# Two-layer tower on one core: loads without a barrier, token and four-head attention scores by pairs of heads on 64-row tiles

## Chip, core and metric

One core of one Trainium2 chip runs the whole kernel in one launch. The metric is the device time of a run in microseconds, from the runs' own clock. The profiled execution is one more run, recorded by the hardware profiler; its span is the time from its first to its last recorded work. Engines: PE is TensorE (PEld its weight loads), DVE is VectorE, ACT is ScalarE, POOL is GpSimd, SP is SyncE, which here only starts DMAs.

## The reference, cut to what matters

A batch of 8 sequences of 256 token ids goes through a tower of width 64. All arithmetic is float32.

```python
h = emb[x] + POS_ENC                                   # (8, 256, 64)
for l in range(4):                                     # "token layers": 8 heads of 8
    q, k, v = per-head projections of h with wq[l], wk[l], wv[l]
    w = softmax(q @ k.T / sqrt(8))                     # no mask
    h = layernorm(h + concat(w @ v) @ wo[l] + bo[l]) * gamma[l] + beta[l]
    h = layernorm(h + relu(h @ w1[l] + b1[l]) @ w2[l] + b2[l]) * gamma[l] + beta[l]
h = h + attention(layernorm(h))     # 8 heads of 64, causal, keys against queries
h = h + ffn_block(layernorm(h))     # rmsnorm, 4 heads of 16 on 2 key heads, rotary, causal;
                                    # then rmsnorm and 8 experts of 170 (silu), best 2
h = h + one_head(layernorm(h))      # one head of 64
h = h + experts(layernorm(h))       # 8 experts of 128 (gelu), best 2
```

## The kernel before

**Chains and passes.** A sequence is one chain's work: 256 tokens as two tiles of 128. `CHAINS = 4` chains run interleaved and `PASSES = 2` passes cover the 8 sequences. Each chain owns its SBUF tiles and two PSUM banks, the two halves of `both[c]`; `by_turns` names these banks as `(bt, bs)`. Each engine has one program per chain (`pe_chain`, `act_chain`, `dve_chain`, `pool_chain`, `sp_chain`), a Python generator that yields between steps. `in_turns` weaves the four into one instruction stream by a string of digits in `TURNS`: each digit lets that chain issue its next step. The order on each engine is therefore fixed when the program is built. Between engines and between dependent instructions stand semaphores, one set per chain, with counts kept by `Counts`; an engine that waits holds up all chains behind it.

**Head.** A first block of the program loads everything: SP starts `ids`, then the packed weights (lines 427 to 432), GpSimd gathers the 16 tiles of token rows by indirect DMA (L439), VectorE clears tiles (L447 to L460), and after all loads it folds the eight-head layer's weights: it centres three of them (L464), TensorE multiplies them per head (L505) into chain 0's banks, and VectorE copies them out (L483) and makes bf16 copies of constants (L466 to L478). ScalarE makes the mask pieces (L492, L495). A second block with the chains starts when all engines are done with the first.

**Token layer.** In each layer of each chain q and k are split into bf16 parts so that float32 products come out of bf16 matmuls: 6 parts of 8 values and three more rows make 51 rows of a slot of 64 (`SLOT`), and two heads lie one over the other in 128 rows. L540 turns them (`turn_pairs`). ScalarE copies the turned k into `kT` in two halves (L939): `kT` has a place for each of the 8 heads with its own 64 rows filled and the other 64 zero, cleared once per sequence by VectorE (L1186). The queries are copied by VectorE (L1210, `qTa`) and, after the maxima are added as rows, by ScalarE (L945, `qTb`). Scores are made twice. L566 makes them row by row of queries, one head per bank (256 keys for each of two query tiles: 512 columns), and VectorE takes the row maxima (L1214). L580 makes them turned with the maximum subtracted, one head per bank, and ScalarE takes the exponential (L951). The banks alternate from head to head: while one is read, the next head's scores go into the other. L591 multiplies with v on 32-column tiles, and projections, layer norms and the hidden layer follow (L600, L531, L615, L622; VectorE L1121 to L1158; GpSimd computes the reciprocal roots, L1457 and L1458).

**Later layers.** The eight-head layer already works by pairs on 64-row tiles: its scores (L681, L695) put two heads side by side in the two row halves of the array and in the two banks, its masks are added by `masked_halves` (L661), and maxima (L1258, L1260) and exponentials (L983) are taken over both banks. The four-head layer works one head at a time: each head's keys lie in 32 of 128 rows of a place in `k4T`, scores are two float32 matmuls (L667, L668 or L673, L674) and a bf16 mask matmul over the whole array (`masked`, L654); maxima are L1315 and L1316, exponentials L1005.

## Time and profile before

| | us |
|---|---|
| device time, three runs: median (lowest, highest) | 910.35 (909.39, 911.7) |
| device time of the profiled execution | 910.14 |
| its span | 908.2 |

| engine | busy us | share of the span | instructions |
|---|---|---|---|
| TensorE matmuls | 799.7 | 88% | 7208 |
| VectorE | 663.2 | 73% | 2460 |
| ScalarE | 538.1 | 59% | 1206 |
| GpSimd | 209.2 | 23% | 533 |

Mean granted clock of TensorE: 0.968 of full speed. Float32 matmuls and weight loads show as two instructions each, so the instruction counts of float32 lines are twice the number of calls. Busy time is the time in which at least one instruction of the engine or of the group runs; where instructions overlap, it is less than their number times the mean duration. A matmul's shown end includes its way through the array, while the next may start before it.

### The profile page before, as it was taken

The page shows a single profiled execution, that of the slowest core. Times are in us where ns is not written, and L with a number is a line of the kernel's source. Part 1 is how long each engine was busy: PE and PEld are TensorE (multiplying, and loading weights), DVE is VectorE, ACT ScalarE, POOL GpSimd, SP SyncE. Part 2 cuts the span into 40 slices and gives each one's busy share as a digit, 9 for nine tenths or more (in the row PEclk, how much of TensorE's full clock was granted, in tenths as well). Part 3 has the DMA queues.
Part 4 walks back from the last instruction along what each step waited for, and adds up shares of the span by engine and source line. Part 5 has one row for each costly group of instructions (what it writes and reads, how often), then busy time and mean ns, then how long its engine had stood idle before and what let it go on. Part 6 is the DMA issues. An engine that isn't in the chain of part 4 may idle for free.

```text
span 908.2 us, 19345 instructions
## 1 busy us (share of the span) xinstructions
PE 799.7 (88%) x7208; PEld 573.3 (63%) x7208; DVE 663.2 (73%) x2460; ACT 538.1 (59%) x1206; POOL 209.2 (23%) x533
## 2 busy tenths in 40 slices
PE   1589899989999999899699989898899999989986
PEld 1357566666668886566455666666657888756653
DVE  5696969879676767747779588987868676676573
ACT  2387787868633335534668778786873423654464
POOL 6212223222312211102401222213232121110220
PEclk9999999999999999899899999999999999979969
DMA  6000000000000000000000000000000000000000
GB/s 201 3 1 2 1 1 2 1 1 2 1 2 2 2 1 1 1 2 1 4 4 8 1 2 1 2 1 2 1 2 2 2 2 1 1 1 1 1 1 12
DMA packets 3551, 6.41 MB, mean 7 GB/s; under 512 B 2777, under 2 KB 2921, under 8 KB 3201
## 3 DMA queue, kind: packets, MB, share of 16 engines
q1 hardware_dynamic: 2946, 4.67, 1.7%
q8 instruction: 56, 0.92, 0.4%
q0 software_dynamic: 512, 0.53, 0.3%
q14 instruction: 37, 0.30, 0.1%
HBM read 4.59 MB, written 0.52 MB: 6 GB/s over the span
## 4 chain that ended last, share of the span: by engine, by line
PE 57%; DVE 22%; ACT 12%; issue 4%; POOL 2%; DVEq 0%; ACTq 0%; POOLq 0%
PE both L591 6%; DVE nm L1214 5%; PE both L531 4%; ACT pr L951 4%; PE both L566 4%; PE both L785 4%; PE both L816 3%; PE both L540 3%; PE both L615 3%; PE both L524 3%; PE both L580 3%; PE both L681 2%; PE both L695 2%; ACT rT L939 2%; PE both L846 2%
## 5 line engine op out<-in xcount | busy, mean ns | idle before, releaser
L1214 DVE TENSOR_REDUCE nm<-both 128x2 f32<-128x512 f32 x256 | 168.0, 681 | 22.9 <-PE both L566 22.2
L951 ACT ACTIVATE pr<-both 128x512 f32<-128x512 f32 x256 | 142.5, 610 | 10.6 <-PE both L580 9.3
L566 PE MATMUL both<-rT 128*128 128x256 bf16 x512 | 93.7, 279 | 13.6 <-DVE nm L1214 5.7
L580 PE MATMUL both<-rT 128*128 128x256 bf16 x512 | 91.4, 274 | 10.1 <-ACT pr L951 6.6
L1457 POOL TENSOR_SCALAR var<-mv 128x2 f32<-128x2 f32 x104 | 23.0, 221 | 319.5 <-DVE mv L1126 187.2
L1458 POOL TENSOR_TENSOR rstd<-var,minus_half 128x2 f32<-128x2 f32 x120 | 84.7, 707 | 9.4
L531 PE MATMUL both<-resident,hT 128*128 128x64 f32 (+3 forms) x416 | 76.7, 308 | 6.0 <-ACT hT L917 4.8
L531 PEld LDWEIGHTS both<-resident,hT 128*128 128x128 f32 x416 | 62.8, 204 | 18.4 <-ACT hT L917 7.3
L917 ACT COPY hT<-both 64x256 f32<-64x256 f32 x120 | 44.0, 372 | 48.6 <-PE both L524 47.7
L566 PEld LDWEIGHTS both<-rT 128*128 128x128 bf16 x512 | 41.9, 100 | 47.1 <-DVE nm L1214 20.0
L939 ACT COPY rT<-both 64x1024 bf16<-64x1024 bf16 x64 | 64.3, 1005 | 10.1 <-PE both L540 8.9
L580 PEld LDWEIGHTS both<-rT 128*128 128x128 bf16 x512 | 40.6, 98 | 39.6 <-ACT pr L951 27.5
L591 PE MATMUL both<-pr,v 128*32 128x256 f32 x1024 | 64.4, 383 | 0.7 <-ACT pr L951 0.4
L540 PE MATMUL both<-eye_b,vb 128*128 128x128 bf16 x768 | 58.3, 226 | 7.2 <-POOL vb L1483 5.2
L540 PEld LDWEIGHTS both<-eye_b,vb 128*128 128x128 bf16 x768 | 49.4, 102 | 17.1 <-POOL vb L1483 6.6
L1396 DVE TENSOR_TENSOR pr<-pr,both 128x512 f32<-128x512 f32 x48 | 32.2, 683 | 28.4 <-ACT pr L1037 27.9
L983 ACT ACTIVATE pr<-both 128x768 f32<-128x768 f32 x32 | 25.9, 811 | 43.4 <-PE both L661 43.1
L1037 ACT ACTIVATE pr<-both 128x512 f32<-128x512 f32 x48 | 28.4, 597 | 29.3 <-PE both L818 17.4
L591 PEld LDWEIGHTS both<-pr,v 128*32 128x32 f32 x1024 | 29.4, 109 | 24.0 <-issue 7.9
L930 ACT CAST vb<-both 128x192 bf16<-128x192 f32 x128 | 31.6, 337 | 19.2 <-PE both L531 18.7
L816 PE MATMUL both<-hT,resident 64*128 64x256 f32 x128 | 38.8, 441 | 3.2 <-DVE pr L1390 1.7
L785 PE MATMUL both<-pr,resident 128*64 128x256 f32 x320 | 39.1, 391 | 1.7 <-DVE pr L1407 1.5
(243 smaller groups left out, 2066.9 us busy)
## 6 DMA issues: line engine op xcount, KB each, us to landing
resident<-packed SPq DMA_DIRECT2D x1, 2728.0 KB
resident<-packed SPq DMA_DIRECT2D x1, 621.6 KB
pr<-packed SPq DMA_DIRECT2D x1, 512.0 KB
out<-s SPq DMA_DIRECT2D x8, 64.0 KB, 1.7
tokens<-table,ids POOLq DMA_INDIRECT x16
rT<-nmT SPq DMA_DIRECT2D x16, 4.0 KB
rT<-nmT SPq DMA_DIRECT2D x8, 1.0 KB
pr<-packed SPq DMA_DIRECT2D x1, 102.0 KB
```

Source lines behind the costliest of these rows:

```text
L531: last = pe.matmul(dst[:, t * n:(t + 1) * n], lhs[:, t * P:(t + 1) * P], rhs, start=True, stop=True)
L540: last = pe.transpose(d[:, q, t * P:(t + 1) * P], src[:, h0:h0 + 2, :].rearrange("p a b -> p (a b)"), eye_b[:])
L566: last = pe.matmul(by_turns[n % 2][:, t * S:(t + 1) * S], qTa[c][:, n // 2, t * P:(t + 1) * P], kT[c][:, n // 2, n % 2, :], start=True, st ...
L580: last = pe.matmul(by_turns[n % 2][:, t * S:(t + 1) * S], kT[c][:, n // 2, n % 2, t * P:(t + 1) * P], qTb[c][:, n // 2, :], start=True, st ...
L591: last = pe.matmul(by_turns[half][32 * j:32 * j + 32, 0:S], v8[c][:, t, 4 * half + j, :], pr[c][:, 4 * half + j, t * S:(t + 1) * S], start ...
L785: return pe.matmul(bs[D * half:D * half + D, 0:S], w(name, k * D, (k + 1) * D), tile, start=(k < 2), stop=(k >= n - 2 and last_of), tile_p ...
L816: up1 = pe.matmul(bs[:, cols], w("moe_up", j * P, (j + 1) * P)[0:D], hT[c][0:D, :], start=True, stop=True, tile_position=(0, 0))
L917: eng.copy(dst[c][0:D, :], src[0:D, 0:S]).then_inc(sig[name][c], 1)
L939: eng.copy(kT[c][SLOT * a:SLOT * (a + 1), :, a, :], bs.bitcast(BF16)[SLOT * a:SLOT * (a + 1), :].rearrange("p (q s) -> p q s", q=PAIRS)).t ...
L951: eng.activation(pr[c][:, n, :], by_turns[n % 2][:], ACT.Exp, scale=TOK_HD ** -0.5).then_inc(sig["exp"][c], 1)
L1214: dve.tensor_reduce(nm[c][:].rearrange("p (t h) -> p t h", t=TILES)[:, :, n], by_turns[n % 2][:].rearrange("p (t s) -> p t s", t=TILES), X ...
L1458: pool.tensor_tensor(rstd[c][:], var[c][:], minus_half[:], ALU.pow).then_inc(sig["rstd"][c], 1)
```

## The change

Four parts.

1. **Head.** The first block is gone. SP starts the loads in `sp_chain` of chain 0: `ids` and the first 256 columns (`eye`, `enc`) of the 128-row weights, then, after a VectorE clear, the q/k/v weights and the two tensors that the folding needs, then the other 65-row weights, then the rest. Waits on these loads stand where each is first used. GpSimd gathers a chain's two tiles of rows at the start of its own program, and those of the second pass before the norm that follows the token layers. The clears and constants are two generators in `dve_chain`: `clear_first` in front of chain 0, `fold_weights` in front of chain 3 (whose tiles now hold the weights to fold), with TensorE's fold in front of chain 3's program. ScalarE makes the masks in front of chain 3's second layer.
2. **Token layers.** `kT` has 64 rows per head, two heads in 128 rows, without zeros: one copy, no clear. Scores take four matmuls on two 64-row tiles, one head of the pair into each bank. Maxima and exponentials are taken over both banks (1024 columns) for each pair. A chain's next scores wait until both are read.
3. **Four-head layer.** The same with two pairs of heads and `masked_halves`; the full-array mask `later_b` is gone.
4. **Order.** `TURNS` is new for every engine.

```diff
-                for n in range(TOK_HEADS):
-                    if n < 2:
-                        wait("kT")
-                    else:
-                        pe.wait_ge(sig["max"][c], cnt.now("max") + n - 1)
+                wait("kT")
+                for q in range(PAIRS):
+                    if q:
+                        wait("max")
                     for t in range(TILES):
-                        last = pe.matmul(by_turns[n % 2][:, t * S:(t + 1) * S], qTa[c][:, n // 2, t * P:(t + 1) * P],
-                                         kT[c][:, n // 2, n % 2, :], start=True, stop=True)
+                        for dst, r in halves:
+                            last = pe.matmul(dst[:, t * S:(t + 1) * S], qTa[c][r, q, t * P:(t + 1) * P], kT[c][r, q, :],
+                                             start=True, stop=True, tile_position=(r.start, 0))
                     last.then_inc(sig["scores"][c], 1)
                     yield
...
+                for q in range(PAIRS):
+                    if q:
+                        wait("exp")
                     for t in range(TILES):
-                        last = pe.matmul(by_turns[n % 2][:, t * S:(t + 1) * S], kT[c][:, n // 2, n % 2, t * P:(t + 1) * P],
-                                         qTb[c][:, n // 2, :], start=True, stop=True)
+                        for dst, r in halves:
+                            last = pe.matmul(dst[:, t * S:(t + 1) * S], kT[c][r, q, t * P:(t + 1) * P], qTb[c][r, q, :],
+                                             start=True, stop=True, tile_position=(r.start, 0))
                     last.then_inc(sig["scores"][c], 1)
                     yield
...
-            for n in range(GQA_HEADS):
-                if n >= 2:
-                    pe.wait_ge(sig["max"][c], cnt.now("max") + n - 1)
-                causal_natural(by_turns[n % 2], lambda t: q4T[c][:, t * P:(t + 1) * P],
-                               lambda a, b: k4T[c][:, n, a:b]).then_inc(sig["scores"][c], 1)
-                yield
+            for m in range(GQA_PAIRS):
+                if m:
+                    yield
+                    wait("max")
+                for t, cols, n in ((0, slice(0, P), P), (1, slice(P, P + S), S)):
+                    for dst, r in halves:
+                        pe.matmul(dst[:, cols], q4T[c][r, t * P:(t + 1) * P], k4T[c][r, m, 0:n], start=(t == 0), stop=False,
+                                  tile_position=(r.start, 0), skip_group_check=True)
+                masked_halves(0).then_inc(sig["scores"][c], 1)
...
-                for a in range(2):
-                    eng.copy(kT[c][SLOT * a:SLOT * (a + 1), :, a, :],
-                             bs.bitcast(BF16)[SLOT * a:SLOT * (a + 1), :].rearrange("p (q s) -> p q s", q=PAIRS)
-                             ).then_inc(sig["kT"][c], 1)
+                eng.copy(kT[c][:].rearrange("p q s -> p (q s)"), bs.bitcast(BF16)).then_inc(sig["kT"][c], 1)
...
-                    eng.activation(pr[c][:, n, :], by_turns[n % 2][:], ACT.Exp, scale=TOK_HD ** -0.5).then_inc(sig["exp"][c], 1)
+                    eng.activation(pr[c][:, 2 * q:2 * q + 2, :], both[c][:], ACT.Exp, scale=TOK_HD ** -0.5).then_inc(sig["exp"][c], 1)
...
-                    dve.tensor_reduce(nm[c][:].rearrange("p (t h) -> p t h", t=TILES)[:, :, n],
-                                      by_turns[n % 2][:].rearrange("p (t s) -> p t s", t=TILES), X_AXIS, ALU.max, negate=True
+                    dve.tensor_reduce(nm[c][:].rearrange("p (t q a) -> p a t q", t=TILES, a=2)[:, :, :, q],
+                                      both[c][:].rearrange("p a (t s) -> p a t s", t=TILES), X_AXIS, ALU.max, negate=True
...
-                eng.activation(pr[c][:, n, 0:CAUSAL], (bs, bt)[n % 2][:, 0:CAUSAL], ACT.Exp, scale=GQA_HD ** -0.5
+                eng.activation(pr[c][:, m:GQA_HEADS:GQA_PAIRS, 0:CAUSAL], both[c][:, :, 0:CAUSAL], ACT.Exp, scale=GQA_HD ** -0.5
...
-            dve.memset(kT[c], 0.0).then_inc(sig["clear_k"][c], 1)
...
+            def clear_first():
+
+                dve.memset(W[VS][D:P, 0:n_qkv], 0.0).then_inc(made_dve, 1)
+                dve.memset(W[VS][D:P, n_qkv:], 0.0).then_inc(made_dve, 1)
+                yield
+                dve.memset(minus_half[:], -0.5).then_inc(made_dve, 1)
+                for k in range(CHAINS):
+                    dve.memset(hT[k][D:P], 0.0).then_inc(made_dve, 1)
+                dve.wait_ge(made_dve, 3 + CHAINS)
+                for k in range(CHAINS):
+                    dve.memset(hT[k][D:VS, :], 1.0).then_inc(made_dve, 1)
+                    dve.memset(v8[k][:, :, :, TOK_HD + 1:32], 0.0).then_inc(made_dve, 1)
+                    dve.memset(v8[k][:, :, :, TOK_HD:TOK_HD + 1], 1.0).then_inc(made_dve, 1)
+                yield
+                dve.wait_ge(eye_loaded, 16)
+                dve.tensor_copy(eye_b[:], eye).then_inc(made_dve, 1)
+                yield
+
+            def fold_weights():
+
+                dve.wait_ge(made_dve, MADE_FIRST)
+                dve.wait_ge(fold_loaded, 32)
+                for k, name in enumerate(("att_k", "att_q", "att_vi")):
+                    m = w(name).rearrange("p (n e) -> p n e", e=D)
+                    dve.tensor_tensor(fold[:, k], m, m[:, :, D - 1:D].to_broadcast([D, ATT_HEADS, D]), ALU.subtract
+                                      ).then_inc(made_dve, 1)
+                yield
...
+                for k, dst in enumerate((att_g, att_v)):
+                    dve.wait_ge(folded_pe, k + 1)
+                    dve.tensor_copy(dst[:], by_turns[k][:].rearrange("p (n e) -> p n e", n=ATT_HEADS)).then_inc(made_dve, 1)
+                    yield
+                dve.wait_ge(made_dve, MADE_FOLD)
+
+            if g == 0 and c == 0:
+                yield from clear_first()
+            if g == 0 and c == CHAINS - 1:
+                yield from fold_weights()
...
+            if g == 0:
+                pool.wait_ge(ids_loaded, 16)
+                yield from gather(0)
...
+            if g == 0:
+                pool.wait_ge(made_dve, MADE_DVE)
+            if g + 1 < PASSES:
+                yield from gather(g + 1)
...
+            if g == 0 and c == 0:
+                sp.dma_start(ids[:], x).then_inc(ids_loaded, 16)
+                sp.dma_start(W[P][:, 0:n_eye], packed[P][:, 0:n_eye]).then_inc(eye_loaded, 16)
+                yield
+                sp.wait_ge(made_dve, 1)
+                sp.dma_start(W[VS][0:VS, 0:n_qkv], packed[VS][:, 0:n_qkv]).then_inc(qkv_loaded, 16)
+                for parts in (D, GATE_ROWS):
+                    sp.dma_start(W[parts], packed[parts]).then_inc(fold_loaded, 16)
+                yield
+                sp.wait_ge(made_dve, 2)
+                sp.dma_start(W[VS][0:VS, n_qkv:], packed[VS][:, n_qkv:]).then_inc(rows_loaded, 16)
+                sp.dma_start(W[P][:, n_eye:], packed[P][:, n_eye:]).then_inc(rest_loaded, 16)
+                yield
```

The waits added for the loads, all in the first pass only: TensorE waits for `eye_loaded` before the first transpose, `qkv_loaded` and `clear_first` before the first projection, `rows_loaded` before the first output projection, `rest_loaded` before the second hidden matmul, and for all constants and masks before the eight-head layer; VectorE waits for `eye_loaded`, its rows, and `rest_loaded` before the first layer norm; GpSimd for `rest_loaded` before its first norm and for the constants before the eight-head layer; ScalarE for both before the experts.

## Rows read from the trace of the kernel before

**Rows 1.** The page, busy times of the whole span.
```profile
PE 799.7 (88%) x7208; PEld 573.3 (63%) x7208; DVE 663.2 (73%) x2460; ACT 538.1 (59%) x1206; POOL 209.2 (23%) x533
```
**Rows 2.** Windows: window, length, busy PE, PEld, DVE, ACT, POOL; clock; DMA; GB/s.
```profile
0.00:10.00 10.00, 0.00 (x0) 0.00 (x0) 7.45 (x27) 1.28 (x1) 5.97 (x10) 1.00 0.78 242
18.00:26.00 8.00, 3.68 (x64) 3.52 (x64) 6.41 (x17) 4.36 (x20) 4.03 (x5) 1.00 0.11 21
26.18:235.00 208.82, 183.71 (x1770) 130.55 (x1774) 169.35 (x583) 157.62 (x349) 53.24 (x137) 0.98 0.01 1
235.00:442.00 207.00, 190.95 (x1640) 141.27 (x1628) 141.72 (x569) 89.21 (x202) 44.46 (x118) 0.97 0.01 2
470.00:680.00 210.00, 190.39 (x1851) 131.61 (x1847) 167.00 (x590) 163.12 (x358) 50.47 (x134) 0.98 0.01 2
680.00:870.00 190.00, 179.22 (x1528) 134.91 (x1525) 131.13 (x521) 80.65 (x179) 36.20 (x95) 0.96 0.01 2
```
**Rows 3.** Timeline of the head and first layer: start, duration, operation, idle before, releaser.
```profile
1.29 2.10 DVE L447 MEMSET resident<- 64x2448 f32 x1 [1.29 <-PEq L1592]
2.69 1.20 POOL L439 DMA_INDIRECT tokens<-table,ids  x1 [2.26 <-DMA ids<-x]
...
18.03 1.90 DVE L464 TENSOR_TENSOR pr<-pr 64x512 f32<-64x512 f32 x3 [8.38 <-DMA resident<-packed]
...
21.75 1.08 POOL L439 DMA_INDIRECT tokens<-table,ids  x1 [0.31 <-issue]
...
26.18 0.36 DVE L1182 TENSOR_TENSOR h<-tokens,resident 128x64 f32<-128x64 f32 x2 [1.54 <-PEq L422]
...
64.47 0.29 DVE L1236 TENSOR_TENSOR s<-both,h 128x128 f32<-128x128 f32 x1
```
**Rows 4.** Groups by line and shape, whole span: busy us, mean ns, idle before.
```profile
L1214 DVE TENSOR_REDUCE nm<-both 128x2 f32<-128x512 f32 x256 | 168.0, 681 | 22.9 <-PE both L566 22.2
L951 ACT ACTIVATE pr<-both 128x512 f32<-128x512 f32 x256 | 142.5, 610 | 10.6 <-PE both L580 9.3
L566 PE MATMUL both<-rT 128*128 128x256 bf16 x512 | 93.7, 279 | 13.6 <-DVE nm L1214 5.7 <-DVE rT L1210 5.2 <-ACT rT L939 1.8
...
L939 ACT COPY rT<-both 64x1024 bf16<-64x1024 bf16 x64 | 64.3, 1005 | 10.1 <-PE both L540 8.9
...
L983 ACT ACTIVATE pr<-both 128x768 f32<-128x768 f32 x32 | 25.9, 811 | 43.4 <-PE both L661 43.1
L661 PE MATMUL both<-later_rows,eye_rows 64*128 64x256 bf16 x256 | 24.6, 269 | 0.0
...
L1258 DVE TENSOR_REDUCE nm<-both 128x2 f32<-128x256 f32 x32 | 13.5, 421 | 14.0 <-PE both L661 13.9
...
L1186 DVE MEMSET rT<- 128x1024 uint32 x8 | 7.3, 912 | 1.3 <-issue 1.3
```
**Rows 5.** Timeline of TensorE in a token stretch, two heads between the rows.
```profile
228.22 0.38 PE L580 MATMUL both<-rT 128*128 128x256 bf16 x2
...
228.65 0.38 PE L580 MATMUL both<-rT 128*128 128x256 bf16 x2
```
**Rows 6.** Timeline of TensorE around a tiled group of the eight-head layer.
```profile
309.59 0.27 PE L654 MATMUL both<-later_b,eye_b 128*128 128x256 bf16 x1
309.79 0.48 PE L695 MATMUL both<-rT,hT 64*128 64x256 f32 x1
...
310.11 0.38 PE L695 MATMUL both<-rT,hT 64*128 64x256 f32 x1
...
310.55 0.39 PE L661 MATMUL both<-later_rows,eye_rows 64*128 64x256 bf16 x4
310.86 0.30 PE L524 MATMUL both<-resident,hc 128*64 128x128 f32 x1
```
**Rows 7.** Timeline of TensorE in the four-head layer, one head.
```profile
313.45 0.60 PE L673 MATMUL both<-pr 128*128 128x256 f32 x2
...
314.22 0.60 PE L673 MATMUL both<-pr 128*128 128x256 f32 x2
```

367 lines of the change are left out of this document (173 added, 194 removed).

## The prediction

> **What bounds the kernel now.** I read the page's busy times first. TensorE is busy 799.7 of 908.2 us, VectorE 663.2, ScalarE 538.1 [rows 1]. A share of the whole span hides the stages, so the windows come next [rows 2]. Until 26.18 us no token is worked on [rows 3]. Two token stretches (208.8 and 210.0 us) hold most of the four token layers of each pass: TensorE is busy 88 and 91% of them, VectorE 81 and 80%, ScalarE 75 and 78%. In the stretches that follow (207.0 and 190.0 us) TensorE stands at 92 and 94% and VectorE under 70%. So the middle stages are TensorE's, the token stages belong to three nearly balanced engines under a fixed order written out in the program, and the head belongs to the loads. A busy TensorE in the token stages is not all streaming: a head's two matmuls start 0.22 us after the previous head's, though each pair shows 0.38 us (two heads from 228.22 to 228.65) [rows 5]; that tail is covered when the next chain follows at once, and counts as busy when it does not.
>
> **The base of the sum** is the profiled execution: span 908.2 us, device time 910.14, which is 1.94 more. The median of the three runs is 910.35, the same within 0.02%.
>
> **Head.** VectorE starts the folding when all loads are there, at 18.03 us; the last gather is issued at 21.75 for 1.08 us; the first `h` is made at 26.18 [rows 3]. After the change chain 0 needs `ids`, `eye` with `enc`, its own two gathers and `clear_first`. The first gather starts at 2.69; 16 of them reach to 21.75, a pitch of 1.27, so the second ends near 5.2, and 22.83 to 26.18 bounds landing and start of the next block together at 3.3: rows there by 8.5 at the latest. `clear_first`: VectorE works 7.45 us on all clears until 10 [rows 2]; some 1.8 of these (`gT`, `gp`, `sel_b`, `b2_b`) go to the folding, some 0.4 (`eye_b`, `minus_half`) come in, so it ends near 1.29+6.1 = 7.4. The first `h` is near 8, 18 us earlier. The folding is moved, not removed: VectorE is busy 6.41 us from 18 to 26, less about 1.5 for the copies that go (`later_b`) or go elsewhere (`eye_b`), plus the 1.8 of clears: 6.7 us, now among the first steps of chain 0. Gone are the clears of `kT`, 0.91 us each, four in the first pass [rows 4]. Net 3.1 us on VectorE, which I take as wholly on the path, since the chains start one after another there: 3. TensorE's 3.68 us of folding and ScalarE's 4.4 of masks (its busy time in 18 to 26) [rows 2] are hidden by the fill, in which both wait for the first chains' steps; without that cover they cost 8. The largest load goes last, behind two waits of SyncE for VectorE's clears; nothing else is queued on SyncE so early. Its first user on VectorE comes after the first output projection, which stands at 64.47, 38 us after the first `h` [rows 3], so at about 46 afterwards; all loads are there by 18.03 today, and 10 us more would cost nothing. POOL's gathers for the second pass, two per chain of about 1 us, now stand in front of the norm that follows the token layers; they can hold an `rstd` up by 2 us, four times. POOL is busy 23%: I take 0, with 4 as the upper bound (8 of 8 us if none were hidden). Head: 18-3 = 15, bounds 5 and 19.
>
> **Token layers, TensorE.** Per pair of heads and direction there are now four matmuls of 256 columns on the full array, 0.43 us from start to start (228.22 to 228.65) [rows 5]. Afterwards there are four on two 64-row tiles. The nearest rows are the mask matmuls of line 661, same shape and type: 24.6 us for 256, 0.096 each, against 93.7/512 = 0.183 for the token scores [rows 4]. Two run at a time, so a group streams in 0.22: 0.21 saved, over 8 sequences x 4 layers x 4 pairs x 2 directions = 256 groups 55 us. But changing the tile shape costs, and the trace shows it. Going in, a bf16 matmul of one 0.107 pitch is followed only after 0.20 (309.59 to 309.79), and the first tiled pair takes 0.32 (309.79 to 310.11) where the next three, of 256, 128 and 128 columns, take 0.44, so 0.22 for 256; going out, the last four of 256 bf16 columns take 0.31 instead of 0.21 (310.55 to 310.86) [rows 6]. In costs 0.2, out 0.1, a mean of 0.16 for each change. A group alone among full-array work gains nothing then: 0.22+0.3 = 0.52 against 0.43. The neighbours in the written order decide. I walked both order strings, a turn being what `pe_chain` issues between two yields: changes of shape go from 294 to 527, and of the 256 token groups 43 have tiled neighbours on both sides, 138 on one, 75 on none. The 233 more cost 37 us, some 33 of them in the token layers: 55-33 = 22 us saved there, bounds -10 (some 20 more from weight loads laid open) and 55 (changes free).
>
> The Trainium skill (TensorEngine Tiling (Array Packing), Key Properties) states that changing the tiling mode drains TensorE, a rule against this change; the rows at both edges agree with it. It gives no price. By its other statement alone, that tiles run independently, the sum would keep the full 55.
>
> **Token layers, the readers.** The 256 maxima over 512 columns cost 168.0 us, 0.656 each; 256 columns more cost 681-421 = 260 ns, so one over 1024 costs 0.656+0.52 = 1.18 and 128 of them 151: 17 us less, and 7.3 for the `kT` clears. The exponentials cost 142.5, 0.557 each; 256 columns more cost 811-610 = 201 ns, so 128 at 0.96 are 123: 20 less. The half copies into `kT` take 1.005 each on 64 partitions; one copy on 128 has the same columns, so 32 of 64 us go [rows 4]. ScalarE loses 52 us, VectorE 24. `kT` comes 1 us earlier per layer.
>
> In the token stretches TensorE goes from 374 to 352, VectorE from 336 to 312, ScalarE from 321 to 269 [rows 2]: 6, 7 and 16% down. A fixed order over balanced engines shrinks by about what its two fuller ones lose, 7% of 419 = 29, and a little more for ScalarE. Against it, `both[c]` is one buffer of two banks from now on: a chain can't fill one while the other is read. The order covers this: between two score steps of a chain stood mostly none or one of others (276 of 448), now two or more (162 of 192). I take 33, bounds 8 and 58.
>
> **Four-head layer.** A head costs TensorE 0.77 us each way (313.45 to 314.22) [rows 7], so 6.1 per sequence. The tiled form is that of the eight-head layer, 1.07 for two heads with masks (309.79 to 310.86) [rows 6], 4.3 for four. 1.8 x 8 = 14 us in stretches where TensorE is busy over 92%: 13 taken, bounds 8 and 18. The readers get cheaper too and don't bind.
>
> **Sum:** 910.1-15-33-13 = 849 us. The tail is untouched. A changed order of activations could add or drop table loads: 0 taken.
>
> **Rivals.** (a) The banks bind: reading limits the token layers, which give 8 instead of 33: 874 us. For it: VectorE waited 22.2 us for the scores, TensorE 5.7 for the maxima [rows 4], a balance that turns once TensorE delivers both banks at once. Against it: both readers get lighter. Chance 0.17. The Trainium skill (TensorEngine Tiling (Array Packing), PSUM Bottleneck) states that tiling speeds up TensorE but not the emptying of PSUM: this is that rule's case, and the trace bears it out as far as VectorE's 81% goes. (b) Changes of shape hide in waits that exist anyway and the lighter ScalarE counts: head 18, token layers 55, four heads 17: 820 us. For it: TensorE is idle for 45 us of the token stretches [rows 2]. Chance 0.16. (c) The head gives 5, because gathers land late beside 4 MB of loads and chain 0 waits for POOL: 859. Chance 0.09. (d) Slower: each score step leaves TensorE waiting for the longer read, 0.52 us more per maximum and 0.40 per exponential, 128x0.92 = 118 on top of 849: 967 us. It decides from 61/118, half of the steps, on. For it: 30 of 192 revisits have at most one foreign step between them; against it the other 162. Chance 0.03. (e) The tiled pairs don't run together: no streaming gain, 37 us of changes: 910-15+37-24 = 908, no change. The mask rows speak against it. Chance 0.02.
>
> **How the numbers follow.** Forecast 849 us, chance 0.53, own range 832 to 866. The 8 in 10 range takes in most of (a) to (c): 818 to 876. A measurement can tell about 0.3% from no change. Faster by more, the forecast with (a) to (c): 0.95; within, (e): 0.02; slower, (d): 0.03.
>
> **What would show it.** Right: first `h` near 8 us; score lines of 512 matmuls at 0.1 us busy each; 128 maxima near 1.2 us, 128 exponentials near 1.0, 32 `kT` copies of 1.0; token stretches near 193 us with TensorE no more idle than now; four heads without the full-array mask. Wrong: waits of TensorE for maxima and exponentials grown by tens of us, or token stretches as long as now.

## The result, and the profile after

| | before | after |
|---|---|---|
| median of the runs, us | 910.49 (909.39 to 911.7, 4 runs) | 901.83 (901.79 to 903.66, 4 runs) |
| ratio to before, 95% interval | | 0.9902 [0.9884, 0.9921] |
| span of the profiled execution, us | 908.2 | 901.9 |
| its mean granted clock | 0.968 | 0.937 |

The change makes the kernel 8.7 us faster, 1.0%; the prediction was 849 us, 61 us less than before, with a range of 818 to 876. The sign was right and the size was not: six sevenths of the expected gain are missing. (Ratios compare the fast runs of each version, those within 1.5% of its fastest, with the fast runs of the kernel before.)

The page of the changed kernel, busy times of the whole span (it answers to [rows 1]):

```profile
PE 769.9 (85%) x7272; PEld 521.3 (58%) x7272; DVE 643.8 (71%) x2290; ACT 509.7 (57%) x1040; POOL 205.1 (23%) x532
```

Every engine does less, and TensorE's 30 us less are more than the whole gain: what was taken away was work, and it was replaced by waiting. The same windows as in [rows 2]:

```profile
0.00:10.00 10.00, 0.00 (x0) 0.00 (x0) 6.31 (x20) 1.28 (x1) 6.45 (x12) 1.00 0.83 187
18.00:26.00 8.00, 7.45 (x72) 6.67 (x68) 5.50 (x25) 2.67 (x8) 4.67 (x9) 1.00 0.04 9
26.18:235.00 208.82, 173.95 (x1718) 111.43 (x1716) 160.43 (x500) 137.06 (x278) 46.69 (x120) 0.89 0.01 1
235.00:442.00 207.00, 188.35 (x1718) 134.72 (x1720) 143.18 (x564) 97.78 (x208) 49.93 (x127) 0.96 0.01 3
470.00:680.00 210.00, 179.49 (x1854) 114.77 (x1850) 159.27 (x536) 145.46 (x279) 53.41 (x145) 0.95 0.01 2
680.00:870.00 190.00, 172.60 (x1600) 124.85 (x1600) 135.87 (x534) 95.53 (x196) 33.81 (x91) 0.99 0.01 2
```

The third line is the one to read. In the first token stretch TensorE, VectorE and ScalarE are all less busy than in [rows 2] (173.95, 160.43, 137.06 against 183.71, 169.35, 157.62), and the granted clock is 0.89 there where it was 0.98. The groups by line and shape, whole span, that answer to [rows 4]:

```profile
L1211 DVE TENSOR_REDUCE nm<-both 128x4 f32<-128x1024 f32 x128 | 154.6, 1219 | 20.2 <-PE both L497 19.7
L887 ACT ACTIVATE pr<-both 128x1024 f32<-128x1024 f32 x128 | 129.9, 1035 | 19.5 <-PE both L511 18.8
...
L497 PE MATMUL both<-rT 64*128 64x256 bf16 x512 | 54.1, 294 | 22.0 <-DVE nm L1211 16.5 <-ACT rT L877 2.2 <-DVE rT L1207 2.1
L511 PE MATMUL both<-rT 64*128 64x256 bf16 x512 | 52.2, 285 | 17.3 <-ACT pr L887 13.3 <-ACT rT L881 2.2
...
L877 ACT COPY rT<-both 128x1024 bf16<-128x1024 bf16 x32 | 32.5, 1017 | 11.1 <-PE both L454 10.7
```

The costs of the instructions are what the prediction said: 1.22 us for a maximum, 1.04 for an exponential, 1.02 for a `kT` copy, 0.106 and 0.102 for a score matmul. The waits of TensorE have grown: 16.5 us for the maxima in front of line 497, where 5.7 stood in [rows 4], and 13.3 for the exponentials in front of line 511, where the kernel before has 6.6. ScalarE now waits 18.8 us for the scores instead of 9.3; VectorE waits 19.7, a little less than the 22.2 of before. A timeline near the start shows the new form of the wait, the bank pairs of two chains written and read by turns:

```profile
29.52 5.75 DVE L1211 TENSOR_REDUCE nm<-both 128x4 f32<-128x1024 f32 x5
30.80 0.39 PE L497 MATMUL both<-rT 64*128 64x256 bf16 x4 [0.32 <-DVE nm L1211]
31.93 0.39 PE L497 MATMUL both<-rT 64*128 64x256 bf16 x4 [0.74 <-DVE nm L1211]
33.06 0.39 PE L497 MATMUL both<-rT 64*128 64x256 bf16 x4 [0.74 <-DVE nm L1211]
34.19 0.61 PE L497 MATMUL both<-rT 64*128 64x256 bf16 x4 [0.74 <-DVE nm L1211]
```

The pitch of 1.13 us is that of the maxima, five in 5.75 us without a gap, so here VectorE is full and TensorE waits two thirds of the time. (One chain alone could not keep this pitch: its round is the scores and then the maximum. The semaphores of these groups alternate between chains 0 and 1.) The head, on VectorE, answers to [rows 3]:

```profile
8.34 0.07 DVE L1134 MEMSET v<- 128x16 f32 x1
13.38 0.36 DVE L1180 TENSOR_TENSOR h<-tokens,resident 128x64 f32<-128x64 f32 x2 [4.65 <-DMA tokens<-table,ids]
13.66 1.88 DVE L1146 TENSOR_TENSOR pr<-pr 64x512 f32<-64x512 f32 x3
...
25.32 0.49 DVE L1180 TENSOR_TENSOR h<-tokens,resident 128x64 f32<-128x64 f32 x2
```

The first `h` is made at 13.38 instead of 26.18, not at 8: chain 0's two gathers were issued at 2.61 and 4.12 and landed at 11.6 and 13.3, behind the large loads. Then the folding starts, and the other chains' `h` follow at 19.17, 20.40 and 25.32.

Where do the stages end? From the first maximum and the last exponential of each pass's token layers, and the end of the span (us):

```
                          first pass      second pass      end
before                    35.5 to 243.7   461.5 to 678.0   908.2
after                     27.1 to 242.9   458.7 to 675.4   901.9
```

The token layers start 8.4 us sooner and end 0.8 us sooner: the first stretch got longer, from 208.2 to 215.8, and the second stayed at 216.7 (216.5 before).

### The profile page after: what moved, and what is told of

Same layout as the page of the kernel before. It is cut to its first block, busy times and chain, and to the rows that moved or that the text cites. A ratio compares the mean times of both kernels' runs of the same rounds, so it can differ in the third digit from the quotient of the medians.

```text
span 901.9 us, 19187 instructions
## 1 busy us (share of the span) xinstructions
PE 769.9 (85%) x7272; PEld 521.3 (58%) x7272; DVE 643.8 (71%) x2290; ACT 509.7 (57%) x1040; POOL 205.1 (23%) x532
## 4 chain that ended last, share of the span: by engine, by line
PE 51%; DVE 26%; ACT 13%; issue 5%; POOL 2%; DMA 2%; SPq 0%; DVEq 0%; ACTq 0%
DVE nm L1211 7%; PE both L520 5%; PE both L445 5%; ACT pr L887 4%; PE both L711 4%; PE both L454 4%; PE both L438 3%; PE both L545 3%; PE both L742 3%; PE both L554 2%; PE both L497 2%; PE both L599 2%; PE both L613 2%; PE both L772 2%; DVE s L1283 1%
## 5 line engine op out<-in xcount | busy, mean ns | idle before, releaser
L1211 DVE TENSOR_REDUCE nm<-both 128x4 f32<-128x1024 f32 x128 | 154.6, 1219 | 20.2 <-PE both L497 19.7
L887 ACT ACTIVATE pr<-both 128x1024 f32<-128x1024 f32 x128 | 129.9, 1035 | 19.5 <-PE both L511 18.8
L445 PE MATMUL both<-resident,hT 128*128 128x64 f32 (+3 forms) x416 | 82.0, 324 | 5.8 <-ACT hT L843 5.1
L497 PE MATMUL both<-rT 64*128 64x256 bf16 x512 | 54.1, 294 | 22.0 <-DVE nm L1211 16.5
L511 PE MATMUL both<-rT 64*128 64x256 bf16 x512 | 52.2, 285 | 17.3 <-ACT pr L887 13.3
L520 PEld LDWEIGHTS both<-pr,v 128*32 128x32 f32 x1024 | 34.3, 113 | 29.3 <-issue 15.5
L978 ACT ACTIVATE pr<-both 128x512 f32<-128x512 f32 x48 | 28.1, 597 | 33.8 <-PE both L744 21.1
L438 PE MATMUL both<-resident,h 128*64 128x128 f32 x128 | 29.0, 313 | 20.8 <-DVE h L1180 15.0
L497 PEld LDWEIGHTS both<-rT 64*128 64x128 bf16 x512 | 17.0, 97 | 50.6 <-DVE nm L1211 30.2
L881 ACT COPY rT<-both 128x512 bf16<-128x512 bf16 x64 | 34.6, 603 | 19.7 <-PE both L454 19.6
L711 PE MATMUL both<-pr,resident 128*64 128x256 f32 x320 | 43.9, 425 | 1.8 <-DVE pr L1405 1.6
L511 PEld LDWEIGHTS both<-rT 64*128 64x128 bf16 x512 | 16.5, 96 | 45.2 <-ACT pr L887 27.7
```

The lines of the kernel that those rows point to most:

```text
L438: last = pe.transpose(dst[0:D, t * P:(t + 1) * P], src[:, t, :], eye)
L445: last = pe.matmul(dst[:, t * n:(t + 1) * n], lhs[:, t * P:(t + 1) * P], rhs, start=True, stop=True)
L497: last = pe.matmul(dst[:, t * S:(t + 1) * S], qTa[c][r, q, t * P:(t + 1) * P], kT[c][r, q, :], start=True, stop=True, tile_position=(r.sta ...
L511: last = pe.matmul(dst[:, t * S:(t + 1) * S], kT[c][r, q, t * P:(t + 1) * P], qTb[c][r, q, :], start=True, stop=True, tile_position=(r.sta ...
L520: last = pe.matmul(by_turns[half][32 * j:32 * j + 32, 0:S], v8[c][:, t, 4 * half + j, :], pr[c][:, 4 * half + j, t * S:(t + 1) * S], start ...
L711: return pe.matmul(bs[D * half:D * half + D, 0:S], w(name, k * D, (k + 1) * D), tile, start=(k < 2), stop=(k >= n - 2 and last_of), tile_p ...
```

## The experiments

### One cause at a time in the token layers

**e1_full_array** puts the token scores back on the full array, with the same banks and order.

```diff
-                            last = pe.matmul(dst[:, t * S:(t + 1) * S], qTa[c][r, q, t * P:(t + 1) * P], kT[c][r, q, :],
-                                             start=True, stop=True, tile_position=(r.start, 0))
+                            last = pe.matmul(dst[:, t * S:(t + 1) * S], qTa[c][:, q, t * P:(t + 1) * P], kT[c][:, q, :],
+                                             start=True, stop=True)
```

> The changed kernel, with the token scores on the full array again (same number of matmuls, same two banks, same order, no tile positions; the two heads of a pair are then added up, so its output is not the reference's). TensorE streams 256 x 0.21 = 55 us more and is spared most of the 233 changes of tile shape. Theory 'clock and waits' (TensorE has spare time in the token layers, which shows as idle gaps and as granted clock of 0.86 to 0.93): the extra work fills gaps, the clock of 50 to 250 us rises above 0.93, time within 10 us of 902. Rival 'changes of shape' (they ate what the tiles saved): 10 us or more faster than the changed kernel. Rival 'tiles pay' (the loss is elsewhere): 20 us or more slower, 922 and up.

**e2_twice** issues each score group twice.

```diff
-                        for dst, r in halves:
+                        for dst, r in halves + halves:
```

> The changed kernel with every token score group issued twice in a row (the second writes the same values). 256 x 0.22 = 55 us more of TensorE at full clock. 'Clock and waits': time rises by less than 15 us and the granted clock of the token stretches rises. If TensorE still bounded the token layers: 40 to 55 us more, 940 to 957.

**e4_pairs_old_order** is the kernel before with the token pairs alone, in its own order of turns.

```diff
-                for n in range(TOK_HEADS):
-                    if n < 2:
-                        wait("kT")
-                    else:
-                        pe.wait_ge(sig["max"][c], cnt.now("max") + n - 1)
+                wait("kT")
+                for q in range(PAIRS):
+                    if q:
+                        wait("max")
...
+                    yield
+                    yield
```

> The kernel before with part 2 alone (token layers by pairs on 64-row tiles, both banks read at once, one kT copy, no clear) under the order of before, with an empty turn where the second head's was. Theory 'bank pair' (a chain can't be filled while it is read, and the order of before counted on that): slower than before, 920 to 950, with TensorE's waits for maxima and exponentials several times the 5.7 and 6.6 us of before. If the lighter engines count by themselves: 880 to 905.

**e7_half_maxima** halves what a maximum reads.

```diff
-                                      both[c][:].rearrange("p a (t s) -> p a t s", t=TILES), X_AXIS, ALU.max, negate=True
+                                      both[c][:].rearrange("p a (t s) -> p a t s", t=TILES)[:, :, :, 0:S // 2], X_AXIS, ALU.max, negate=True
```

> The changed kernel, but each of the 128 maxima over a bank pair reads only the first 128 of the 256 scores of a row, so this computes other shifts for the exponentials than the reference's. VectorE's reading of a bank pair falls from 1.22 to some 0.68 us, 69 us in all, and nothing else changes. If VectorE's own load bounds the token layers, up to 69 us go: 835 to 845 us. If the round of one chain's bank pair does (written, read, written again, four times in a row for each chain and layer, while other chains' turns lie between), only the part of the round that others don't cover goes: 128 / 4 chains = 32 readings in a row of each chain, 32 x 0.54 = 17 us: 880 to 890 us. If the order written by hand leaves it waiting for something else (TensorE's or ScalarE's turns), under 6 us: 896 us or more.

Measured: e1 899.7 us (ratio 0.9871 [0.9822, 0.9921]), e2 909.4 (0.9976 [0.9958, 0.9995]), e4 972.4 (1.067 [1.0612, 1.0729]), e7 880.2 (0.965 [0.9614, 0.9686]). The page of e1, its groups, and the same groups of e4:

```profile
PE 775.7 (86%) x7272; PEld 562.8 (63%) x7272; DVE 645.1 (72%) x2290; ACT 509.9 (57%) x1040; POOL 205.2 (23%) x532
...
L497 PE MATMUL both<-rT 128*128 128x256 bf16 x512 | 79.5, 280 | 19.2 <-DVE nm L1211 14.4 <-DVE rT L1207 2.4 <-ACT rT L877 1.8
L511 PE MATMUL both<-rT 128*128 128x256 bf16 x512 | 78.2, 276 | 13.9 <-ACT pr L887 11.1 <-ACT rT L881 1.5
```

```profile
L1209 DVE TENSOR_REDUCE nm<-both 128x4 f32<-128x1024 f32 x128 | 155.9, 1221 | 51.3 <-PE both L567 50.7
L946 ACT ACTIVATE pr<-both 128x1024 f32<-128x1024 f32 x128 | 131.3, 1031 | 42.5 <-PE both L582 41.8
L567 PE MATMUL both<-rT 64*128 64x256 bf16 x512 | 54.0, 293 | 38.1 <-DVE nm L1209 29.3 <-DVE rT L1205 4.5 <-ACT pr L946 3.5
L582 PE MATMUL both<-rT 64*128 64x256 bf16 x512 | 53.6, 292 | 30.6 <-ACT pr L946 25.3 <-ACT rT L940 3.0 <-issue 1.4
```

The same groups of e2:

```profile
L497 PE MATMUL both<-rT 64*128 64x256 bf16 x1024 | 79.6, 277 | 16.9 <-DVE nm L1211 12.6 <-DVE rT L1207 1.7 <-ACT rT L877 1.7
L511 PE MATMUL both<-rT 64*128 64x256 bf16 x1024 | 77.8, 272 | 10.6 <-ACT pr L887 8.4 <-ACT rT L881 1.1
```

Three things follow. First, the tiles are worth nothing in this order, and e1 and e2 together say why. Both stream about the same (157.7 and 157.4 us busy on the two lines, 51 more than the changed kernel), yet e2 is 7.6 us slower than the changed kernel and e1 2.1 us faster. They differ in the changes of tile shape. Counted from the matmuls of the traces in order of time, there are 526 in the changed kernel and in e2, 284 in e1 and 286 in the kernel before. So as much streaming as the tiles save is worth at most 7.6 us here, and some 240 changes of shape, with the additional instructions of e2, cost the 9.7 us between e2 and e1: at most 0.04 us for each. Within e1 the stages don't move alike: its token layers take 208.3 us in the first pass (215.8 in the changed kernel) and 221.6 in the second (216.7).

Second, the pairs of banks are dear under an order that was made for single banks: 61 us more, past the 920 to 950 that was expected, with waits for the readers of 29.3 and 25.3 us. That is not all waiting for banks: e4 also has 550 changes of shape and 163 us at the lower clock (58 before), and no run takes these apart. The rewritten order pays the 61 us back, and not much more. Third, reading a pair is on the path: 0.53 us less for each of 128 readings (1219 to 687 ns) gives 21.6 us, a third of the 67.8 us that VectorE saves. The branch of the round expected 880 to 890 us, and it is far from the 835 to 845 of a VectorE that bounds the whole stage. The run does not tell a chain's own round from spells like that in the timeline above, in which VectorE is full for a while.

**The granted clock.** In e1 the work came back and so did the clock: TensorE is at its lower level, 1.2 GHz, for 47 us of the span, against 115 in the changed kernel and 58 in the one before; from 50 to 250 us the mean is 1.00 in e1 and 0.89 in the changed kernel. e2 has 45 us. Of the 57 us that the changed kernel has more than the one before, 44 lie in the token layers of the first pass. Its first spell begins at 34.1 us and lasts 6.8, right behind the four waits of the timeline above; the window from 30 to 44 us:

```profile
30.00:44.00 14.00, 7.91 (x80) 4.64 (x78) 13.04 (x27) 5.28 (x9) 1.01 (x3) 0.76 0.00 0
```

What this costs can be estimated within one kernel, where runs of the same program have different clocks: e13 below ran 859.2 us at a mean clock of 0.966 and 848.4 at 0.982, e9 873.4 at 0.961 and 866.0 at 0.972. A mean clock of 0.966 over 859 us is 58 us at 1.2 GHz, 0.982 over 848 is 31: 27.9 us less of it and 10.8 us less time, 0.39 us for each; e9 gives 0.37. Other kernels give less: e12 0.31 (881.2 us at 0.979, 875.0 at 0.990), e11 0.29 (878.5 at 0.962, 869.0 at 0.980), e4 0.26 (977.5 at 0.916, 970.6 at 0.929) and the kernel before 0.13 (922.8 at 0.916, 909.5 at 0.969). So one us at 1.2 GHz goes with 0.13 to 0.39 us of time. The Trainium skill (TensorE: Matmul & The Clock Gate, Terms) puts the penalty at the throttled time x (1 - K/N), which at half the clock is 0.5; the runs show less. A likely reason, not tested, is that part of the doubled matmuls lies in waits. By this estimate the 57 us more at 1.2 GHz cost the changed kernel 7 to 22 us, and e1's 68 us less gave it 9 to 27. So "TensorE's time is free here" is too strong: the 7.6 us that the streaming costs in e2 would be 17 to 35 at a constant clock, and the clock takes the rest back. No run held the clock fixed, and what makes a run longer may also lower its clock, so the split is an estimate; what was shown is the sum of both, 7.6 us in e2 and nothing in e1.

### The head

**e3_rows_first** holds the large loads back.

```diff
+                sp.wait_ge(sig["rows"][0], 16 * TILES)
                 for parts in (D, GATE_ROWS):
                     sp.dma_start(W[parts], packed[parts]).then_inc(fold_loaded, 16)
```

> The changed kernel, where SyncE starts the loads of the folding and all later ones only when chain 0's two gathers have landed. First h near 8.7 us instead of 13.4. If what the head gives is carried to the end: 4 to 5 us faster, 897. If the token layers swallow it (waits fixed by the order): within 2 us of 902.

**e5_head_alone** gives the kernel before the new head, its token and four-head layers as they were. The order is the old one with the head's turns put in front, and ScalarE's masks with `later_b` are one stretch of turns of the last chain.

```diff
     "PE": (
-        "0000100010001001221101010010132003121220002200232130223311013103131312131132210223102231302223132230"
+        "0033001000100010012211010100101320031212200022002321302233110131031313121311322102231022313022231322"
```

> The kernel before with the new head alone: loads in order of need, no barrier, folding in front of the last chain's program; its token layers and its four-head layer stay as they were, and its order by hand is the old one, with the head's new turns put in front. Theory A (a later start is passed on to the end): first h at 13 us as in the changed kernel instead of 26.2, so 910.5 - 13 = 897 us, and the eight-head layer's reductions (280.9 us in the kernel before) at 268. That would make the other two parts of the change worth +4 us together. Theory B (the 13 us are lost while the late chains catch up, since the last chain's rows land last and it has the folding in front): 905 us or more, with the reductions at 276 or later. Between the two, 900 to 904: the head carries all of the change's gain, and the other parts cancel out.

**e8_masks_gathers_moved** takes two stalls out of the changed kernel.

```diff
-                for half in (slice(0, D), slice(D, P)):
-                    for k in range(2):
+                half, k = slice(D * (c // 2), D * (c // 2) + D), c % 2
...
-                    yield from masks()
+                if g == 0 and l == 1:
+                    masks()
...
+                if g == 0 and l in (1, 2):
+                    n = (CHAINS + c) * TILES + l - 1
+                    pool.indirect_dma_start(
...
-                yield from gather(g + 1)
+                yield
```

> The changed kernel, order and banks as they are, with two things moved that stand in the way in its trace: ScalarE's 20 mask copies (4.4 us in one turn from 80.4 us on, behind which TensorE waits 1.9 us) are split among the four chains, 5 copies each, 1.1 us; and POOL's eight row gathers for the second pass, which stand in front of the norms between 234 and 260 us (2.3 us for a pair), are issued one at a time after norms of the second and third token layer. If these stalls carry the loss: 4.4 + some 4 us less, 893 to 895 us, and the eight-head reductions start at 275 instead of 282.7. If the order absorbs them (each engine takes its turns in a fixed row, and the late one is another): within 2 us of the changed kernel, 900 to 904.

Measured: e3 899.8 us (0.984 [0.9777, 0.9903]), e5 913.4 (1.0024 [1.0004, 1.0044]), e8 0.9898 [0.9867, 0.9930] of the kernel before, against 0.9902 for the changed kernel (its ten runs lie between 895.9 and 912.4 us). In e3 the first `h` is made at 8.44, since chain 0's gathers now land at 5.5 and 6.6. But the folding waits until 13.34 for its loads, and the next four gathers land at 12.4 to 20.9 instead of 15.0 to 17.9. The first maximum comes at 28.6, 1.5 us later than in the changed kernel, and the median is 2 us better, with runs from 892.9 to 901.7: the branch "swallowed". In e5, whose head is the whole change, nothing is gained: 2.6 us are lost. Of the 12.8 us that its first `h` comes sooner, 8.1 are left at the first maximum (27.4 instead of 35.5). Its timeline shows where most of the rest goes:

```profile
95.83 0.68 DVE L1235 TENSOR_REDUCE nm<-both 128x2 f32<-128x512 f32 x1
96.08 0.30 ACT L869 CAST eye_rows<-resident 64x128 bf16<-64x128 f32 x1
...
98.51 0.88 ACT L872 CAST later_rows<-resident 64x128 bf16<-64x128 f32 x4
99.42 0.90 ACT L875 CAST later_b<-resident 128x128 bf16<-128x128 f32 x4
100.22 1.07 ACT L911 ACTIVATE pr<-both 128x512 f32<-128x512 f32 x2
100.86 0.13 PEld L518 LDWEIGHTS both<-rT 128*128 128x128 bf16 x2 [4.34 <-ACT pr L911]
...
101.93 0.69 DVE L1235 TENSOR_REDUCE nm<-both 128x2 f32<-128x512 f32 x1 [4.51 <-PE both L504]
```

The masks, which the barrier's time had hidden, now stand in ScalarE's order with everybody behind them: a norm at 89.8 us was 6.6 us ahead of the kernel before, and one at 106.4 is only 1.6 ahead. At 254.4 us 0.3 is left. Then come POOL's gathers (the second pass's rows, in front of an `rstd`):

```profile
253.33 0.69 POOL L1481 TENSOR_TENSOR rstd<-var,minus_half 128x2 f32<-128x2 f32 x1
254.19 1.06 POOL L1498 DMA_INDIRECT tokens<-table,ids  x1 [0.17 <-issue]
255.55 0.95 POOL L1498 DMA_INDIRECT tokens<-table,ids  x1 [0.30 <-issue]
256.54 0.47 POOL L1480 TENSOR_SCALAR var<-mv 128x2 f32<-128x2 f32 x2
```

The norm behind it is made at 257.91 instead of 257.38, after a wait of 1.82 us instead of 1.00, so the gathers cost 0.8 us there. The eight-head layer's first reduction is at 284.0 instead of 280.9, 2.6 us more; in between TensorE is at 1.2 GHz from 257.8 us on for 6.8 us, where the kernel before has no such spell, and whether that is the reason was not tested. From these rows I expected 8 us from moving both in the changed kernel, and e8 gave nothing: the second branch of its expectation. A stall seen in a timeline is not a gain to be had, when in a fixed order the next wait stands behind it.

### The four-head layer

**e6_four_heads_alone** gives the kernel before the pairs of the four-head layer, with an empty turn where two heads became one pair.

```diff
-            for n in range(GQA_HEADS):
-                if n >= 2:
-                    pe.wait_ge(sig["max"][c], cnt.now("max") + n - 1)
...
+            for m in range(GQA_PAIRS):
+                if m:
+                    wait("max")
...
+                yield
+                yield
```

> The kernel before with the four-head layer's pairs of heads alone, under the old order (where two heads became one pair, the second turn does nothing). The prediction's sum for this part: 13 us less, 897 us. The theory after the pairs of the token layers (two banks of one chain as one buffer, written, read and written again, under an order that counts on them as two): those cost 61 us for 128 pairs, some 0.5 us for each; the four-head layer has 32 pairs whose work before was 64 heads at 0.77 us, so 32 x 0.5 = 15 us slower if it goes alike, 925 us; 910 to 915 if the heavier work that it saves (0.2 to 0.4 us on TensorE for each pair) pays for half of that.

Measured: 914.4 us, 1.003 [0.9996, 1.0063]. Neither the 13 us of gain nor the 15 of loss, but the third branch, 910 to 915. In the profiled run, the longest of the ten (919.3 us), TensorE is busy for 797.5 us against 799.7 [rows 1] and idle for 120 against 108.5, and 89 us of the span are at 1.2 GHz, against 58: the matmuls that are saved come back as waits and as a lower clock.

### The order

**e9_changed_new_order**, **e10_before_new_order** and **e11_head_new_order** take the changed kernel, the kernel before and e5's kernel, and change nothing but the order of turns. It was drawn up by exchanging turns on one engine and keeping what made a sum of measured durations along the waits shorter.

```diff
 TURNS = {
     "PE": (
-        "0033112002031130120101102302302301203210132013201230132103120132310232123010323200121303032110102331"
+        "0001021331102100310132201203302102312031013203201203132013120132302132102301323200120313023101201331"
...
```

> The changed kernel with nothing but a new order of turns: drawn up by two million exchanges of turns on one engine, each judged by adding up the durations measured in the trace of the changed kernel along its waits; that sum goes from 896 (measured: 902) to 848. If the order of turns is what holds the changed kernel at 902, the measured time falls by about as much: 850 to 865 us. If the bank pair (written, read, written again) or an engine's load holds it, no order can give that back: 895 us or more. Between them the share of each.

> The kernel before, likewise with nothing but a new order, by the same search with as many exchanges: its sum goes from 885 to 841 (the 26 us of its head up to the barrier are not in the sum). If the kernel before had as much slack in its order as the changed one, it gains the same 40 to 50 us: 860 to 870 us, and the pairs of banks are worth the difference between this and the changed kernel in its new order less the head's. If its order was close to the best that it can have (it was made for this kernel, the changed one's for the changed), it gains under 10 us: 900 or more.

> The kernel before with the new head alone, again in a new order by the same search: its sum goes from 907 to 851 (this one has its head in it; measured in its old order: 913). Against the kernel before in its new order it gives the worth of the head where the order is made for it: 10 to 15 us if a head that starts 13 us sooner is passed on once the order lets it (852 to 858 us); 0 to 3 if what follows takes it back whatever the order. Against the changed kernel in its new order (its sum: 848) it gives the worth of the pairs: 3 us by the sums, 33 + 13 by the prediction.

| us | order as it came | new order | pass 1, token layers (new order) | pass 2 | end |
|---|---|---|---|---|---|
| before | 910.5 | 882.1 [0.9681, 0.9722] | 35.6 to 235.8 | 447.5 to 654.2 | 880.2 |
| head alone | 913.4 | 874.4 [0.9558, 0.963] | 24.6 to 236.1 | 446.7 to 653.2 | 876.6 |
| changed | 901.8 | 868.7 [0.9519, 0.9563] | 30.5 to 237.0 | 446.8 to 657.5 | 871.5 |

(The intervals are of the ratio to the kernel before in its order.) Order is worth 28 to 39 us to each of the three, more than the change. None of them came down to what was expected (860 to 870, 852 to 858 and 850 to 865 us): the sums had promised 44, 56 and 48 us. With an order made for each in the same way, the version with the head is 7.7 us shorter than the one without, and the two kinds of pairs take off 5.7 more. The 5.7 are not clear of noise: e11 ran 869.0 to 878.5 us and e9 866.0 to 873.4. Each is also one outcome of a search by chance exchanges, and how far two such outcomes for one kernel differ was not measured.

The last columns say where, for the profiled runs. All three end the first pass's token layers within 1.2 us of each other (235.8, 236.1 and 237.0), wherever they began: neither the head's start, 11 us sooner, nor the pairs bring that end forward, and what the head still gives at the end of the span can't be traced to it. In the second pass the token layers take 206.7 and 206.5 us without the pairs and 210.7 with them, so there the pairs lose 4. What follows in the second pass takes 226.0 and 223.4 us without pairs and 214.0 with them, 9 to 12 less; what follows in the first, which holds the same four-head layer, takes 211.7 and 210.6 without and 209.8 with them, 1 to 2 less. And behind the second pass's token layers e10 and e11 stand at 1.2 GHz for 25 and 27 us, e9 for 4. At the prices above that is 3 to 9 us, so how much of the 9 belongs to the four-head pairs stays open. The pages of e10 and e9 show who binds:

```profile
PE 797.9 (91%) x7208; PEld 568.0 (65%) x7208; DVE 663.9 (75%) x2460; ACT 537.7 (61%) x1206; POOL 205.9 (23%) x533
```

```profile
PE 757.7 (87%) x7272; PEld 507.3 (58%) x7272; DVE 646.9 (74%) x2290; ACT 510.7 (59%) x1040; POOL 202.5 (23%) x532
...
L1211 DVE TENSOR_REDUCE nm<-both 128x4 f32<-128x1024 f32 x128 | 154.7, 1218 | 18.4 <-PE both L497 18.0
```

With separate banks the new order fills TensorE to 91%. With bank pairs (and the new head) 40 us less of its work give 9 us less of span; the rest is idle time.

### The token layers once more, in the new order

**e12_full_array_new_order** and **e13_half_maxima_new_order** are the edits of e1 and e7 in e9; **e14_best** is e3's wait and e8's two moves with an order from a longer search.

> The changed kernel in the new order (868.7 us), but with the token scores as matmuls of the full array (the two heads of a pair are added up, so this leaves the separate scores of each head out), same banks, same waits, same order: 55 us more of TensorE's streaming in 256 groups, 0.21 us each, and no change of tile shape. In the changed kernel's first order this cost nothing (899.7 against 901.8). If the new order has used up the slack that hid it, part of it shows: 16 us by the sum of measured durations along the waits, 880 to 890 us, and the tiles are then worth that much in an order made for them. If TensorE's time in the token layers is still free, 866 to 872 us, and the tiles are worth nothing in either order.

> The changed kernel in the new order (868.7 us), but each maximum over a bank pair reads half of the columns, so this computes other shifts for the exponentials: 0.54 us less for each of 128 readings. In the first order this gave 21.6 us. If the round write, read, write again of a bank pair still binds in the new order, it gives about the same: 15 to 22 us, 847 to 854 us. If the new order has hidden the readings behind other chains' turns and something else is late, under 8 us: 861 us or more.

> The changed kernel with the larger loads held back until chain 0's rows have landed, ScalarE's mask copies split among the chains, POOL's gathers for the second pass spread over two layers, and an order from a further 2.5 million exchanges: the sum of measured durations along the waits is 840 us where it is 866 for the kernel that measured 868.7. If order is what is left between these kernels and their engines' load, 845 to 855 us. If the sum has by now been fitted beyond what it can tell (TensorE's clock, which drops where TensorE waits, is not in it), 856 to 868.

Measured: e12 878.2 us (0.965 [0.9624, 0.9675]), e13 855.7 (0.9365 [0.9317, 0.9413]), e14 868.8 (0.9542 [0.9526, 0.9557]). In the new order the tiles do count: without them it takes 9.5 us more, between the two expectations, and that although TensorE is at 1.2 GHz for less time (by the mean clocks of the four runs each, 23 us instead of 55). As in e1, the full array also does without the changes of shape, so the streaming alone may be worth more than 9.5. Half the reading gives 13 us, less than the 15 to 22 of "binds as before" and more than "hidden". e14 is where e9 is, though the sum had promised another 26 us; 868.8 even lies just outside the 856 to 868 of its second branch. That the clock, which is not in the sum, is the reason was not shown. The fastest versions are e9 and e14, 4.6% under the kernel before.

## Why the prediction was wrong

**The base and the unit costs were right, or nearly.** 1.18, 0.96 and 1.005 us were forecast for the maximum, the exponential and the copy, 1.22, 1.04 and 1.02 came; a tiled score matmul was put at 0.1 and measured 0.104. TensorE's score lines fell from 185.1 us by the groups of the page to 106.3. In the two windows of the token stretches TensorE went from 374 to 353 us (352 forecast) and VectorE from 336 to 320 (312 forecast). ScalarE, forecast at 269, stands at 283. Over the whole span it lost 28 us, where 52 were forecast for the token layers alone: 44 of them came, and the new order has 28 loads of activation tables where the old one has 18, at 1.28 us each. The prediction took them at 0; nearly all lie behind the token layers, and what the ten more cost was not tested.

**The step that failed** is "A fixed order over balanced engines shrinks by about what its two fuller ones lose", 33 us. The two fuller engines lost nearly what was forecast, and the token stretches lost nothing (208.2 to 215.8 and 216.5 to 216.7 us). Four things stand in its place. First, the bank pair is one buffer: a chain's scores wait until both banks are read. Under the old order the pairs cost 61 us (e4), and the new orders bought these back; with an order made for each, the first pass's token layers end at the same time with the pairs as without, and the second pass's are 4 us longer. The prediction had written this off with a count of foreign steps between two score steps (it counted 30 of 192 with at most one; by the semaphores of the trace there are some 40). Second, the readings are on that path (e7, 21.6 us; e13, 13). Third, TensorE's saving was over-priced: 55 us of streaming are worth at most 7.6 (e2), and the changes of shape, put at 37 us, cost at most 9.7 (e2 against e1), so of the 22 us net that were reckoned for TensorE nothing came (e1, 2 us faster without the tiles). Fourth, TensorE, which waits more, is granted less clock: 57 us more at 1.2 GHz, an estimated 7 to 22 us, which no term of the sum and no bound had in it. Nothing in the rows of before was read for this, though 58 us at the lower level stood in them too. How the 33 us divide among the four stays open, since they act on each other.

**Rival (a)**, the banks bind, is nearest to what happened, at 0.17 and with a price that was too small: 8 us left instead of 33 was its guess, and the token layers got 7.6 us longer in the first pass. The Trainium skill (TensorEngine Tiling (Array Packing), PSUM Bottleneck), named there, was the right rule to weigh higher: the emptying of PSUM took 1.22 us for a maximum over a pair and 1.03 to 1.04 for an exponential, with the tiles (the changed kernel) and without them (e1).

**The head**, 15 us with bounds 5 and 19, gave 7.7 between versions with orders made for them and nothing in the old one (e11 against e10, e5); in the new orders, too, its start is not passed on through the first pass. The first `h` came at 13.4, not 8, as rival (c) had it (gathers behind loads), but that was 5 us of it and worth 2 (e3). ScalarE's masks "are hidden by the fill" was wrong in its premise: they are hidden where the order puts them there, and in e5 it put them at 95 us, 4.4 us in front of everybody. POOL's gathers were taken at 0 with a bound of 4; the trace of e5 shows one `rstd` late by 0.8 us. Moving both gave nothing (e8), so these are not separate terms: the order decides which of them is late.

**The four-head layer**, 13 us with bounds 8 and 18, gave nothing under the old order (e6: 3.6 us more, an interval that touches no change). In a new order the stage behind the token layers is 9 us shorter with the pairs than without in the second pass and 1 us in the first, with less time at 1.2 GHz in the second. So the 13 us were shown nowhere, and the most that can be read for the part is less than that.

**The other rivals.** (e), tiles that don't run together, falls: twice the matmuls (e2) lengthen a group from 0.39 to 0.61 us, so four on two tiles stream in 0.22. (b) falls with the time, but half of its reason holds: the changes of shape cost far less than 37 us. (d), slower because every score step waits for the longer read, is right in kind of the pairs under the old order; that 972 us for the token pairs alone is near its 967 for the whole change is luck, since it put 118 us on top of 849.

**The signs.** The lines and their prices came as said; the first `h` did not (13.4, not 8). "Waits of TensorE for maxima and exponentials grown by tens of us" came by half (12.3 to 29.8 us), and "token stretches as long as now" in full.

## What to carry to other kernels

Where several chains share engines under an order written by hand, removing work from an engine gives idle time, not speed, until the order is made anew: compare versions each in an order made for it, and ask of every merged buffer what it does to the round of write and read before counting what the merged instruction saves. A sum of measured durations along the waits found orders that gave two thirds of what it promised (28 to 39 us of 44 to 56); searched further, it promised 26 us more and gave none, so don't search it harder than its error of 1 to 3%. Before counting TensorE's saved time, look at the granted clock: what is saved may be taken back by a lower one. And where a change does two things to one engine, as here less streaming and more changes of shape, one run that gives back both and one that gives back a single one tell them apart.

## What the runs showed of the hardware

TensorE's granted clock fell as its work got lighter: 115 us at 1.2 GHz in the changed kernel, 47 and 45 with some 50 us more of streaming (e1, e2), and in the new order 69 and 17 for the same pair of kernels. Between runs of one kernel, one us at 1.2 GHz goes with 0.13 to 0.39 us of time. Some 240 changes of tile shape cost at most 9.7 us (e2 against e1). Two gathers of 128 rows on POOL's queue, issued at 2.6 and 4.1 us, landed at 11.6 and 13.3 beside 4 MB of loads on another queue, and at 5.5 and 6.6 when most of these were held back. A maximum over two banks of 512 columns takes 1.22 us and over half of them 0.69, and beside two such readers the tiles of TensorE, 0.22 us for a group of four (0.39 us shown for four matmuls, 0.61 for eight), are the short side of each round.
